# A macaron block: scores by VectorE, and running sums along the row of a partition

### What does this kernel compute?

```python
# x: (8, 1024, 256) float32; ffn has a hidden width of 1024 and a low-rank term of rank 16
def ffn(x):
    h = bitlinear(x, w_fc) + gate * (x @ v.T @ fast_b.T @ u.T)
    r = maximum(h, 0)
    return bitlinear(r * r, w_proj)

def attn(x):
    h = tanh(x @ W1.T + b1)                  # W1 256x256
    s = (h @ w2.T + b2)[..., 0]              # one score a token
    e = exp(s - max(s, axis=1))
    ctx = cumsum(e[..., None] * x, axis=1) / cumsum(e, axis=1)[..., None]
    return tanh(concatenate((ctx, x), axis=2) @ Wc.T + bc)

x = x + 0.5 * ffn(layernorm(x))
x = x + attn(layernorm(x))
x = x + 0.5 * ffn(layernorm(x))
```

### Which lines change?

Tokens are placed otherwise: partition p holds tokens 8p to 8p+7 of a batch, not tokens p, 128+p, and so on. The running sum over a partition's eight tokens is then made by VectorE while it weights each chunk (`Y[c] = mix * e[c] + Y[c-1]`), three shifted additions sum e itself, and one matmul pair a batch (`total`), with a triangle without its diagonal, gives each partition the sum of all partitions before it. ScalarE copies that (`spread`), GpSimd adds it to Y two chunks at a time (`base`), and VectorE, ScalarE and GpSimd finish a pair of chunks at a time (`pool`). Before, there were 64 `sum` pairs and 56 `carry` pairs in all, and chunk by chunk the same three engines finished.

The hidden layer comes out with tokens on the partitions (24 matmuls of 256 columns for 512 tokens, where 12 of 512 columns were), VectorE adds b1, ScalarE applies tanh in place, and VectorE makes each score by a product with a w2 held on all partitions and a sum along the row. The score matmuls are gone. The table of slots is a new one: the scores and the running sums of a batch stand elsewhere among the tiles. Eight batches, the tiles of A and D, and their operations stay as they are.

```diff
     "full": {
...
-        9.7: [("sum", "C", 0, 5)],
-        10.1: [("stats", "B", 1, 0)],
-        10.4: [("mix", "C", 0, 6)],
-        11.1: [("load", "A", 3, 0)],
-        11.7: [("carry", "C", 0, 5)],
-        12.1: [("sum", "C", 0, 6), ("norm", "D", 0, 0)],
...
+        12.7: [("add", "A", 2, 0), ("exp", "C", 1, 0)],
+        13.4: [("stats", "D", 0, 1)],
+        14.1: [("mix", "C", 1, 0)],
...
-                                     x[s.batch, s.half * G:(s.half + 1) * G, :]
-                                     .rearrange("(c p) d -> p c d", p=P)).then_inc(x_loaded[s.batch % XN][s.half], 16)
+                                     x[s.batch].rearrange("(p c) d -> p c d", p=P)[
+                                         :, s.half * GC:(s.half + 1) * GC, :]).then_inc(x_loaded[s.batch % XN][s.half], 16)
...
-            nc.gpsimd.affine_select(out=tri_f[:, :], in_=ones[:, :], compare_op=ALU.is_ge, fill=0.0,
+            nc.gpsimd.affine_select(out=tri_f[:, :], in_=ones[:, :], compare_op=ALU.is_gt, fill=0.0,
...
-                    elif s.name == "sum":
-                        m = s.chunk
+                    elif s.name == "base":
+                        wait(pool, offset_done, s.batch + 1)
+                        here = Y[:, s.c:s.c + 2, :]
+                        nc.gpsimd.tensor_tensor(here, here, offset[:, 0:D].rearrange("p (a d) -> p a d", a=1)
+                                                .to_broadcast([P, 2, D]), ALU.add).then_inc(based, 1)
+                    elif s.name == "pool":
                         half, c = s.c // GC, s.c % GC
-                        wait(pool, gate_done, m + 1)
-                        here = X[s.batch % XN][half][:, c, :]
-                        nc.gpsimd.tensor_tensor(here, here, th[s.c % 2][:, :], ALU.add).then_inc(x2_ready, 1)
+                        wait(pool, gate_done, s.number + 1)
+                        here = X[s.batch % XN][half][:, c:c + 2, :]
+                        nc.gpsimd.tensor_tensor(here, here, th[s.number % 2], ALU.add).then_inc(x2_ready, 1)
...
-                        wait(act, hid_done, s.number + 1)
-                        if s.number == 0:
-                            act.wait_ge(loaded["b1"], 16)
-                        nc.scalar.activation(hT[:, s.e, :], work[s.bank][:, :], ACT.Tanh,
-                                             bias=b1c[:, s.e:s.e + 1]).then_inc(tanh_done, 1)
+                        wait(act, biased, s.number + 1)
+                        here = hid[:, 2 * s.e:2 * s.e + 2, :]
+                        nc.scalar.activation(here, here, ACT.Tanh).then_inc(tanh_done, 1)
                     elif s.name == "exp":
                         b = s.batch
                         wait(act, minus_peak_done, b + 1)
-                        wait(act, yl_done, CH * b)
-                        nc.scalar.activation(e[:, :], s_all[:, :], ACT.Exp, bias=minus_peak[:, 0:1])\
+                        wait(act, y_done, CH * b)
+                        nc.scalar.activation(e_in[0][:, PAD:], s_all[:, :], ACT.Exp, bias=minus_peak[:, 0:1])\
                             .then_inc(exp_done, 1)
-                        wait(act, sum_done, CH * b)
-                        wait(act, exp_done, b + 1)
-                        nc.scalar.activation(yh[:, :, D:D + 1], e[:, :].rearrange("p (c a) -> p c a", a=1),
-                                             ACT.Copy).then_inc(eh_done, 1)
-                    elif s.name == "mix":
-                        wait(act, mix_done, s.chunk + 1)
-                        nc.scalar.activation(yh[:, s.c, 0:D], mix_bank[:, 0:D], ACT.Copy,
-                                             scale=e[:, s.c:s.c + 1]).then_inc(yh_done, 1)
-                    elif s.name == "sum":
-                        m = s.chunk
-                        wait(act, pre_done, m + 1)
-                        wait(act, x2_ready, m - 1)
-                        nc.scalar.activation(th[s.c % 2][:, :], pre[s.c % 2][:, :], ACT.Tanh)\
-                            .then_inc(gate_done, 1)
+                    elif s.name == "total":
+                        b = s.batch
+                        wait(act, total_done, b)
+                        wait(act, y_done, CH * (b + 1))
+                        wait(act, scan_done, 3 * (b + 1))
+                        nc.scalar.activation(yh[:, 0:D], Y[:, CH - 1, :], ACT.Copy)
+                        nc.scalar.activation(yh[:, D:D + 1], e_sum[:, CH - 1:CH], ACT.Copy).then_inc(yh_done, 1)
+                    elif s.name == "spread":
+                        b = s.batch
+                        wait(act, total_done, b + 1)
+                        wait(act, based, PAIRS * b)
+                        wait(act, den_done, b)
+                        nc.scalar.activation(offset[:, :], base_bank[:, 0:NY], ACT.Copy).then_inc(offset_done, 1)
+                    elif s.name == "pool":
+                        n = s.number
+                        wait(act, pre_done, n + 1)
+                        wait(act, x2_ready, n - 1)
+                        nc.scalar.activation(th[n % 2], pre[n % 2], ACT.Tanh).then_inc(gate_done, 1)
...
+                        wait(dve, tanh_done, 2 * (s.number + 1))
+                        for c in range(GC):
+                            here = s_dot[:, s.half * GC + c:s.half * GC + c + 1]
+                            last = nc.vector.scalar_tensor_tensor(hid[:, c, :], hid[:, c, :], 1.0, w2b[:, :],
+                                                                  ALU.mult, ALU.mult, accum_out=here)
+                        last.then_inc(score_done, 1)
                         wait(dve, score_done, s.number + 1)
                         wait(dve, exp_done, s.batch)
-                        nc.vector.tensor_scalar(s_all[:, s.half * GC:(s.half + 1) * GC], work[s.bank][:, 0:GC],
+                        nc.vector.tensor_scalar(s_all[:, s.half * GC:(s.half + 1) * GC],
+                                                s_dot[:, s.half * GC:(s.half + 1) * GC],
                                                 b2b[:, 0:1], None, ALU.add).then_inc(scored, 1)
+                    elif s.name == "hidden":
+                        wait(dve, hid_done, s.number + 1)
+                        nc.vector.tensor_tensor(hid[:, 2 * s.e:2 * s.e + 2, :],
+                                                work[s.bank][:, :].rearrange("p (c d) -> p c d", c=2),
+                                                b1b[:, :].rearrange("p (a d) -> p a d", a=1).to_broadcast([P, 2, D]),
+                                                ALU.add).then_inc(biased, 1)
...
-                        wait(dve, eh_done, s.batch + 1)
-                        nc.vector.tensor_tensor(yl[:, :, D:D + 1], e[:, :].rearrange("p (c a) -> p c a", a=1),
-                                                yh[:, :, D:D + 1].bitcast(F32), ALU.subtract).then_inc(el_done, 1)
+                        b = s.batch
+                        wait(dve, exp_done, b + 1)
+
+                        for n, (summed, back) in enumerate(((e_in[1][:, PAD:], 1), (e_in[2][:, PAD:], 2),
+                                                            (e_sum[:, :], 4))):
+                            wait(dve, scan_done, 3 * b + n)
+                            nc.vector.tensor_tensor(summed, e_in[n][:, PAD:], e_in[n][:, PAD - back:PAD + CH - back],
+                                                    ALU.add).then_inc(scan_done, 1)
                     elif s.name == "mix":
                         m, c = s.chunk, s.c
-                        wait(dve, yh_done, m + 1)
-                        nc.vector.scalar_tensor_tensor(yl[:, c, 0:D], mix_bank[:, 0:D], e[:, c:c + 1],
-                                                       yh[:, c, 0:D].bitcast(F32), ALU.mult, ALU.subtract)\
-                            .then_inc(yl_done, 1)
-                        nc.vector.tensor_tensor(own[c % 2][:, :], mix_bank[:, D:2 * D], bcb[:, :], ALU.add)\
+                        wait(dve, mix_done, m + 1)
+                        wait(dve, exp_done, s.batch + 1)
+                        weight = e_in[0][:, PAD + c:PAD + c + 1]
+                        if c == 0:
+                            nc.vector.tensor_scalar(Y[:, 0, :], mix_bank[:, 0:D], weight, None, ALU.mult)\
+                                .then_inc(y_done, 1)
+                        else:
+                            wait(dve, y_done, m)
+                            nc.vector.scalar_tensor_tensor(Y[:, c, :], mix_bank[:, 0:D], weight, Y[:, c - 1, :],
+                                                           ALU.mult, ALU.add).then_inc(y_done, 1)
+                        nc.vector.tensor_tensor(own[:, c, :], mix_bank[:, D:2 * D], bcb[:, :], ALU.add)\
                             .then_inc(own_done, 1)
-                    elif s.name == "sum":
-                        m, c = s.chunk, s.c
-                        wait(dve, sum_done, m + 1)
-                        wait(dve, pre_done, m)
```

(78 more changed lines are left out.)

### What does the profiler show before the change?

How to read it: one execution, slowest core, us unless ns; L and a number is a source line. 1 busy time by engine, 2 the same in 40 slices (tenths; PEclk the granted TensorE clock), 3 DMA queues, 4 the chain that set the end, 5 groups by cost and what they waited for, 6 DMA issues and landing times.

```text
span 861.2 us, 14211 instructions
## 1 busy us (share of the span) xinstructions
PE 824.7 (96%) x4988; PEld 721.2 (84%) x4988; DVE 580.3 (67%) x1302; ACT 641.6 (74%) x1163; POOL 243.2 (28%) x329
## 2 busy tenths in 40 slices
PE   3989999999999999999999999999999999899986
PEld 3878888888888898888888888888888787688775
DVE  6567576775677666775767756776677747746764
ACT  6878776887768876788768877688777864865773
POOL 1033222331242322423133312433222403322222
PEclk9999999999999999999999999999999999999998
DMA  7200000001010011001010010100100000000001
GB/s 222 75 21 1 2 1 1 2 1 50 1 49 1 1 51 39 12 1 41 10 50 1 2 49 1 50 1 2 50 25 1 1 1 25 1 25 25 1 25 49
DMA packets 21158, 20.77 MB, mean 24 GB/s; under 512 B 2768, under 2 KB 20576, under 8 KB 21088
## 3 DMA queue, kind: packets, MB, share of 16 engines
q1 hardware_dynamic: 20560, 19.36, 7.2%
q10 hardware_dynamic: 528, 0.52, 0.2%
HBM read 11.49 MB, written 8.39 MB: 23 GB/s over the span
## 4 chain that ended last, share of the span: by engine, by line
PE 71%; DVE 12%; ACT 8%; issue 5%; DMA 2%; POOL 2%; SPq 0%; DVEq 0%; POOLq 0%; ACTq 0%
PE bank L980 20%; PE bank L965 20%; PE bank L1025 7%; PE bank L1000 5%; PE bank L969 5%; PE bank L943 4%; PE bank L955 3%; PE bank L1009 3%; DVE bn L815 3%; ACT r L679 2%; DVE r2l L846 2%; DVE sq L840 2%; PE bank L1035 1%; ACT xn L660 1%; DVE proj_in L898 1%
## 5 line engine op out<-in xcount | busy, mean ns | idle before, releaser
L846 DVE TENSOR_TENSOR r2l<-sq,r2h 128x512 fp32r<-128x512 f32 x256 | 186.5, 730 | 127.4 <-ACT sq L689 113.3
L980 PE MATMUL bank<-projT,r2h 128*128 128x256 f32 x1024 | 254.5, 283 | 6.6 <-DVE ffn L857 5.0
L980 PE MATMUL bank<-projT,r2l 128*128 128x256 f32 x1024 | 249.8, 279 | 0.0
L679 ACT ACTIVATE r<-bank,fc_scale 128x512 f32<-128x512 f32 x256 | 174.6, 682 | 92.5 <-PE bank L969 88.9
L980 PEld LDWEIGHTS bank<-projT,r2h 128*128 128x128 f32 x1024 | 192.9, 188 | 17.5 <-DVE r2l L846 9.9
L965 PE MATMUL bank<-xh,fcT 128*128 128x512 f32 x512 | 204.9, 400 | 0.7 <-ACT r L679 0.5
L965 PE MATMUL bank<-xl,fcT 128*128 128x512 f32 x512 | 200.6, 392 | 0.0
L980 PEld LDWEIGHTS bank<-projT,r2l 128*128 128x128 f32 x1024 | 192.8, 188 | 7.1
L684 ACT ACTIVATE r2h<-r 128x512 fp32r<-128x512 f32 x256 | 161.9, 633 | 23.5 <-PE bank L980 0.4
L618 POOL TENSOR_TENSOR X<-X,proj_in 128x256 f32<-128x256 f32 x64 | 50.7, 792 | 248.6 <-ACT proj_in L715 248.6
L840 DVE TENSOR_TENSOR sq<-r 128x512 f32<-128x512 f32 x128 | 90.4, 706 | 34.2 <-ACT r L679 33.5
(11 more groups left out here) (116 smaller groups left out, 1168.5 us busy)
## 6 DMA issues: line engine op xcount, KB each, us to landing
X<-in_L_attn_x_dram SPq DMA_DIRECT2D x16, 512.0 KB, 5.0
out_dram<-X SPq DMA_DIRECT2D x16, 512.0 KB, 3.2
proj_in<-in_L_ffn_w_proj_dram SPq DMA_DIRECT2D x1, 1024.0 KB, 8.1
fc_in<-in_L_ffn_w_fc_dram ACTq DMA_DIRECT2D x1, 512.0 KB, 5.5
fc_in<-in_L_ffn_w_fc_dram SPq DMA_DIRECT2D x1, 512.0 KB, 4.8
X<-in_L_attn_Wc_dram SPq DMA_DIRECT2D x1, 512.0 KB, 3.8
W_in<-in_L_attn_W_dram SPq DMA_DIRECT2D x1, 256.0 KB, 6.9
bcb<-in_L_attn_bc_dram SPq DMA_DIRECT2D x1, 128.0 KB, 5.9
```

What stands on the lines that cost most here:

```text
L679: nc.scalar.activation(r[t % 2][:, :], work[s.bank][:, :], ACT.Relu, scale=fc_scale[:, s.j:s.j + 1]).then_inc(relu_done, 1)
L846: nc.vector.tensor_tensor(r2l[t % 4][:, :], sq[t % 2][:, :], r2h[t % 4][:, :].bitcast(F32), ALU.subtract)\
L980: last = nc.tensor.matmul(acc[c // 2][:, (c % 2) * D:(c % 2 + 1) * D], half[t % 4][:, c * P:(c + 1) * P], projT[:, s.j, :], start=(s.j == ...
```

### What were the times without the change?

| what | value |
|---|---|
| median of three runs | 862.88 us (862.55 to 864.18) |
| the profiled execution's own time | 863.19 us |
| its span | 861.2 us |
| TensorE busy | 824.7 us, 96% |
| TensorE's weight loads | 721.2 us, 84% |
| VectorE busy | 580.3 us, 67% |
| ScalarE busy | 641.6 us, 74% |
| GpSimd busy | 243.2 us, 28% |
| share of TensorE in the chain that ended last | 71% |

### What happened to the run time?

The edit cost 8.9% of the run time.

The changed kernel takes 940.0 us (938.3 to 941.8, 4 runs) where the kernel before takes 863.5 us measured beside it: a ratio of 1.0886, 95% interval 1.086 to 1.0911. It is 77 us slower. The profiled execution has a span of 938.4 us.

A forecast was written before the change was run, and what follows sets the result against it. The prediction took TensorE to bound the kernel wherever the change acts: 862.9 us before, minus 54 us of TensorE work, plus 5 us of waits on VectorE bursts, gave about 814 us, range 804 to 830 us.

The forecast's parts named there:

- The work that goes and comes on TensorE, net 54 us: On TensorE, score matmuls (27 us) and sum and carry pairs (28.8 us) go, total pairs (2 us) come; hidden layer costs nothing.
- TensorE work comes off the time nearly whole; new waits cost 5 us: TensorE, busy 199.84 of 200 us, bounds the kernel; removed work shortens the time nearly whole, with 5 us allowed for VectorE bursts.
- The clock: TensorE was read at full granted clock between 250 and 450 us; the sum had no term for a slower clock.
- VectorE goes to 630 us: VectorE's busy time rises from 580 to about 630 us, 78% of a shorter span, by biased evictions and w2 products.
- The handover of the batch total hides behind other batches: The batch offset's new handover through four engines has many tiles of other batches to hide behind, except near the end.
- VectorE's load stands in full in the way of the squares: Slower side: VectorE's 50 us delay the squares in full, offset handover exposed 3 us in each of 8 batches: 883 us.

### Why was the prediction wrong?

The prediction said 814 us, 804 to 830, from 54 us less work on a TensorE that was always busy. The kernel took 940.0 us where the one before took 863.5.

**The main cause is the new table of slots.** With every operation of the kernel before and only the places of its steps taken from the new table, the sums put where TensorE doesn't wait for them, the kernel took 942.5 us against 862.0 (ratio 1.0929, 1.0906 to 1.0953): 80 us, as much as the whole change loses. In the 400 us from 250 us, where TensorE was busy for all but 0.4 us in the kernel before, TensorE waits there at the same steps as in the changed kernel: the first matmuls down of a group of tokens for the bank that VectorE empties (11.2 us), the turns of normalized tokens for the norms (7.9), the matmuls up for their low-rank operand zt (4.3). One reservation: the sums and carries have no place in the new table and were put in by hand, and that alone matters, as with another placing of them the kernel took 965.4 us. A better one might take less than 942.5 us, and other tables for the new work weren't tried. So the figure says that this table costs the old work up to 80 us, not that the new work must lose them.

**The table is not all of the miss.** The time came out 126 us above the 814 us forecast. Under the same new table the new work (940.0 us) is hardly faster than the old (942.5 us), though it leaves TensorE some 54 us less to do: TensorE's busy time is 814.8 us where it was 850.6, but its idle time 123.6 us where it was 91.0. So the new work brought waits of its own, 18.6 us of them at the pair of the batch total, and they took what it saved. The score part does so on the old table too: by itself it takes some 27 us off TensorE, and the kernel took 886.8 us, 24 us more than before.

**Why the table costs it** is read from the traces and not isolated by a run of its own. In this kernel all engines work one order of steps. In the new table the norm of phase B's first half stands 1.4 tiles behind its statistics, in the old 4.0, and three chains of statistics, norm and turn end within 3.3 tiles, where the old table has at most two within that. In the 10 us from 365 us of the changed kernel, where these norms stand, ScalarE is busy 9.6 us, against 66% over the span; its norms of 2.06 us push relus back, these the squares, these the emptying of the bank, and TensorE is busy 6.1 of the 10 us. A short distance alone doesn't do it: the old table has a norm only 1.0 tile behind its statistics (phase D, second half), and TensorE had next to no waits there. That points at the crowding, which stays a reading. Three other edits of the changed kernel did not help: the total's pair 1.6 tiles later in five batches (941.9 us), the finishing work spread over ten tiles besides (946.3 us), and one more tile between a tile's matmuls up and down (974.7 us).

**Step by step.**

- *The work that goes and comes on TensorE, net 54 us.* TensorE has 288 matmuls fewer, and where the clock was full the hidden layer's matmuls of 256 columns ran at the pitch that was read (0.12 us). But the saving was never cashed, since TensorE did not stay fed.
- *TensorE work comes off the time nearly whole; new waits cost 5 us.* This is the step that failed. It took the old balance (199.84 of 200 us busy) for a property of the kernel, though the old work loses it under the new table, and the diff replaces the table. The added waits were 87 us, not 5. The 5 us were not worked out from any row.
- *The clock.* The sum had none. The granted clock was 0.66 in the five us from 345, behind a wait of 2.43 us, and 0.50, the lower of its two levels (1.2 of 2.4 GHz), in the five us from 370, with a wait of 1.8 us ahead of them and one of 1.4 us in them. TensorE's busy time came out at 814.8 us where 770.7 were due, 44 us more; the mean clock of 0.955, where it was 0.995, accounts for up to 38 us of that (an estimate from these two figures and the spans). The Trainium skill, page "TensorE: Matmul & The Clock Gate", section "HAM oscillation — how this bites in real kernels", says that a TensorE left waiting between bursts of matmuls starts the next one slow and so pays twice. The trace agrees that the burst behind a wait is slow, though here not from its first matmul: from about one us after the wait of 2.43 us, matmuls of 256 columns came at a pitch of 0.21 us, against 0.12 us.
- *VectorE goes to 630 us.* It went to 671. The moved operations had the lengths expected (0.68 and 0.46 us). The 40 us more are operations that take longer beside GpSimd's: r2l, the low half of a tile's squares, 831 ns in the mean where it was 730 (26 us in all), the square 767 ns where it was 706 (8 us), the denominator's addition 1233 ns, which takes about 0.23 us once GpSimd's addition of the offset is short (8 us). A part of it comes with the table: the old work under it has VectorE busy for 603.5 us, 23 us more than before, with the same operations. With GpSimd's addition of the offset cut to 2 of 256 columns the kernel took 928.4 us, 12 us less, the shorter handover included; r2l still took 809 ns.
- *The handover of the batch total hides behind other batches.* It did not: TensorE waited 18.6 us at it in 8 batches. With the pair 1.6 tiles later in five batches its waits there went, and yet the kernel took 941.9 us, as another wait of 2.40 us came in their place; with GpSimd's addition of the offset cut to 2 columns as well it took 918.6 us, 21 us less than the changed kernel.
- *VectorE's load stands in full in the way of the squares,* the strongest way to the slower side, put at 883 us. It names a real cost: with the score part alone on the old table the kernel took 886.8 us, 24 us more where 27 us less were due. But TensorE's waits grew there at the norms (19.6 us where they were 4.3), and hardly at r2l (3.1 us, 1.4 before). And in the changed kernel the same part saves 5 us (945.5 us with the scores back on TensorE). That kernel and the one with the score part alone have VectorE equally busy (631 us) and nearly the same work on TensorE, and they took 945.5 and 886.8 us: the table and the running sums part them, not VectorE's load.

### What carries over to other kernels?

Where all engines follow one hand-made or searched order of steps, that order is part of the measured time: before crediting removed work, look in the new order for places where several chains (here statistics, norm, turn, and relu, square, emptied bank) end close together, and sum each engine's work there over a few tiles, not over the span. To price a change that comes with a new order, run the old work under the new order. Here a single wait taken away was replaced by the next one in line, so a null result of that kind doesn't clear the step; take two away together.

### What did the runs show of the hardware that was not expected?

A VectorE operation with two SBUF inputs beside GpSimd's work takes up to 2.5 times its length: r2l, with both inputs in SBUF, has a median of 693 ns and a maximum of 1765 ns, while the eviction of the same size with one input from a PSUM bank never passes 693 ns. In the trace of the kernel after, 164 of the 256 r2l have no GpSimd operation of over 0.25 us beside them, and none of these takes more than 695 ns; 8 of the 32 evictions have one beside them and take 683 ns at most. In the kernel after, and last in the kernel before, where single r2l were as long but the mean lower (730 ns):

```profile
L855 DVE TENSOR_TENSOR r2l<-sq,r2h x256: 658/693/1765, 30.2 to 930.3; 128x512 fp32r<-128x512 f32 x128
...
L883 DVE TENSOR_TENSOR hid<-bank,b1b x32: 657/682/693, 75.7 to 809.0; 128x512 f32<-128x512 f32 x32
...
L846 DVE TENSOR_TENSOR r2l<-sq,r2h x256: 656/692/1751, 28.6 to 852.8; 128x512 fp32r<-128x512 f32 x128
```

The Trainium skill, page "SBUF — State Buffer", section "Who interferes with whom", has VectorE and GpSimd share a port pair under an exclusive lock, which an operation with two SBUF inputs needs while GpSimd reads. The trace agrees, with the two rows of the kernel after.

The other was how soon and for how long TensorE turns slow. TensorE waited 2.43 us for the pair of the total, until 344.06 us, and then worked without a break. Its matmuls of 256 columns first came 0.12 us apart, as at full clock; from 345.0 us they came 0.21 us apart, and those of 512 columns 0.43 us, where the full clock has 0.23 us. The granted clock was 0.50 in the us from 345 and 1.00 again from 348.5 us. TensorE in the kernel after, and its row of the five us from 345 (its busy time and count come first, its clock is the 0.66):

```profile
344.06 0.39 PE L1069 MATMUL bank<-yh,tri 128*128 128x258 f32 x1 [2.43 <-DVE yl L928]
...
344.40 0.28 PE L1028 MATMUL bank<-projT,r2h 128*128 128x256 f32 x1
...
345.24 0.41 PE L1028 MATMUL bank<-projT,r2h 128*128 128x256 f32 x1
345.45 0.41 PE L1028 MATMUL bank<-projT,r2l 128*128 128x256 f32 x1
345.66 0.63 PE L1013 MATMUL bank<-xh,fcT 128*128 128x512 f32 x1
346.09 0.63 PE L1013 MATMUL bank<-xl,fcT 128*128 128x512 f32 x1
...
348.87 0.36 PE L1028 MATMUL bank<-projT,r2h 128*128 128x256 f32 x1
```

```profile
345.00:350.00 5.00, 5.00 (x27) 4.41 (x26) 1.78 (x4) 1.87 (x4) 3.95 (x3) 0.66 0.02 3
```
